# Fewer weight loads in LoRA A, a second postponed FFN and a reordered start, in a quantised FFN kernel on one core

## The chip, the cores and the metric

The kernel runs on one core of a Trainium2 chip. The metric is the device time of one execution in microseconds, the median of several; lower is better. The engines are named as in the profile: PE is TensorE (PEld its weight loads), DVE is VectorE, ACT is ScalarE, POOL is GpSimd, SP is SyncE, which here only issues DMAs. SPq and ACTq are the DMA issues of these two.

## What is computed

```python
# x: (128, 32, 512), one LoRA expert per batch row of 32 tokens
def lora_add(base, inp, A, B):                       # rank 16, SCALE 0.5
    t = jnp.einsum('bri,bni->bnr', A[idx], inp)
    return base + jnp.einsum('bor,bnr->bno', B[idx], t) * SCALE
gate = lora_add(x @ W_gate.T, x, A_gate, B_gate)     # 512 -> 1376
up   = lora_add(x @ W_up.T, x, A_up, B_up)
act  = jax.nn.silu(gate) * up
y    = lora_add(act @ W_down.T, act, A_down, B_down) # 1376 -> 512
# then a ternary FFN on y; bitlinear = (row-quantised to 8 bits) @ (weight / mean|w| rounded to -1, 0, 1)
h    = jnp.square(jax.nn.relu(bitlinear(y, w_gate))) * bitlinear(y, w_up)
out  = x + bitlinear(h, w_down)
```

## The kernel before

The 4096 tokens are worked in 16 chunks of 256 tokens (two tiles of 128 rows, eight batch rows of 32 tokens). A chunk i goes through two stages. In the LoRA stage its f32 data and weights are each split into a high and a low f16 half, and a product is three f16 matmuls (`split_products`, L554 to L557: hi·hi, hi·lo, lo·hi). The 1376 outputs of gate and up are worked in 11 tiles (the last has 96 columns), two tiles to a pair: "p 0" to "p 5". A pair is its dense part (`dense_pair`, four half tiles of 12 matmuls of 256 columns) and its LoRA B part (`lora_tile`, L595: four matmuls of 64 columns for each half tile, from `b_gu`). Then follow `down` for row tile 0 and for row tile 1 (33 matmuls of 512 columns each, weights `wd_both`), `lora_a_down` between them (L734: for each of 11 k tiles and three products, four matmuls whose outputs are 32 rows, one for each group of two batch rows, so four column groups of the array), `lora_a` of the next chunk (24 matmuls of 128 columns), `turn_t_gu` (L575) and `down_lora` (L745). In the FFN stage, which runs one chunk behind, a chunk has six blocks "f 0" to "f 5" (L626, L628, weights `w3_area`, activations `qT`) and two `ffn_down` (L752).

In the steady loop (chunks 3 to 14) `STEPS` interleaves p and f steps on four pairs of PSUM banks, so that ACT and DVE work on one pair of banks while PE fills another. The FFN weights are read twice from HBM: once for their mean absolute value (`abs_sum`, ACT L908), and again to be rounded (`ternary_round` on DVE L1269, `ternary_sign` on ACT L897). Until this is done no FFN step can run, so the FFN of chunk 0 is kept: its `q` stays turned in `qT_kept` and its six blocks run in the tail, before those of chunk 15. Chunk 2 has an order of its own, `THIRD_STEPS`, where three f steps come late and in a row, with the rounding between them.

LoRA A's result passes through DVE: `t_d_lanes` (L1161 to L1170) and `t_gu_rows` (L1145 to L1155) mask it, split it and lay it out, PE turns it (L575), and `tst_gu_copy` (L1175) brings it back. LoRA B's weights are gathered by SP (`gather_b` into `b_raw`), split by ACT (`b_hi`, L880 and L888) and DVE (`b_lo`, L1113), and then spread by SP (`spread_b_gu`, L407) into three lanes of `b_gu`. PE waits for these spreads with `s_bgu` ahead of a chunk's first LoRA B matmul. At the end of chunks 0 and 1 PE does the dense part of the next chunk's pair 0 ahead of that wait.

Every engine and each DMA issue queue runs in program order, and semaphores hold the order between engines. In the first chunk, ACT's queue also issues the loads of the weight pieces (14 of gate and up, then 6 of down), SP's the gathers and spreads.

## Time and profile before

| | us |
|---|---|
| median of 3 runs | 1075.18 (1074.82 to 1075.69) |
| the profiled execution | 1074.31 |
| its span, first to last instruction | 1072.5 |
| PE busy | 1040.7 (97%) |
| PE weight loads busy | 737.0 (69%) |
| DVE busy | 600.8 (56%) |
| ACT busy | 368.8 (34%) |
| POOL busy | 133.0 (12%) |
| one turn of the steady loop (from one start of `down` to the next) | 64.57 |

So 1.8 us lie outside the span. PE's busy time counts each matmul with its modelled end, and matmuls overlap; what a stretch of PE costs is read from the distance between the starts of two instructions, not from the durations. The granted clock of the whole execution is 0.994 of 2.4 GHz.

### The profile page before, as it was taken

The page shows a single profiled execution, that of the slowest core. Times are in us where ns is not written, and L with a number is a line of the kernel's source. Part 1 is how long each engine was busy: PE and PEld are TensorE (multiplying, and loading weights), DVE is VectorE, ACT ScalarE, POOL GpSimd, SP SyncE. Part 2 cuts the span into 40 slices and gives each one's busy share as a digit, 9 for nine tenths or more (in the row PEclk, how much of TensorE's full clock was granted, in tenths as well). Part 3 has the DMA queues.
Part 4 walks back from the last instruction along what each step waited for, and adds up shares of the span by engine and source line. Part 5 has one row for each costly group of instructions (what it writes and reads, how often), then busy time and mean ns, then how long its engine had stood idle before and what let it go on. Part 6 is the DMA issues. An engine that isn't in the chain of part 4 may idle for free.

```text
span 1072.5 us, 26614 instructions
## 1 busy us (share of the span) xinstructions
PE 1040.7 (97%) x10453; PEld 737.0 (69%) x10453; DVE 600.8 (56%) x1308; ACT 368.8 (34%) x487; POOL 133.0 (12%) x103
## 2 busy tenths in 40 slices
PE   6799989999999999999999999999999999999997
PEld 5668666776858667586776858668586776857643
DVE  5854757375473745638275473645628365373556
ACT  4556453151321514224151322504224151332334
POOL 1202020010111102011010111102011010111103
PEclk9899998999999999999999999999999999999999
DMA  9998974453446434454443445434454354443123
GB/s 306 330 370 207 271 196 127 118 157 91 108 125 156 128 84 129 118 152 125 115 152 88 115 125 152 132 84 114 129 157 125 102 151 96 121 125 92 35 54 80
DMA packets 138072, 151.34 MB, mean 141 GB/s; under 512 B 71569, under 2 KB 111122, under 8 KB 136114
## 3 DMA queue, kind: packets, MB, share of 16 engines
q1 hardware_dynamic: 123778, 123.19, 43.2%
q10 hardware_dynamic: 14256, 27.63, 7.7%
q8 instruction: 26, 0.43, 0.2%
q14 instruction: 12, 0.10, 0.0%
HBM read 87.16 MB, written 8.39 MB: 89 GB/s over the span
## 4 chain that ended last, share of the span: by engine, by line
issue 75%; POOL 9%; PE 9%; DMA 3%; DVE 2%; ACT 1%; SPq 1%; ACTq 0%; POOLq 0%; DVEq 0%
POOL act_area L1464 9%; PE ps_o L555 1%; PE ps_o L556 1%; PE ps_o L557 1%; DMA b_gu<-b_lo 1%; PE ps_u L752 1%; DMA w_area<-in_wgT 1%; DMA w_area<-in_wuT 1%; PE ps_g L734 0%; PE ps_g L626 0%; PE ps_u L628 0%; DVE wsum L1392 0%; SPq L416 0%; PE ps_u L556 0%; PE ps_g L556 0%
## 5 line engine op out<-in xcount | busy, mean ns | idle before, releaser
L1464 POOL TENSOR_TENSOR act_area<-gact,act_area 128x512 f16<-128x512 f32 x96 | 118.5, 1234 | 885.7 <-DVE act_area L1208 885.7
L1205 DVE SCALAR_TENSOR_TENSOR gact<-ps_u,gact 128x512 f32<-128x512 f32 x64 | 43.8, 685 | 193.3 <-ACT gact L921 193.3
L555 PE MATMUL ps_g<-x_hi,wg_hi 128*128 128x256 f16 (+1 forms) x508 | 139.5, 275 | 9.1 <-DVE wg_lo L1113 8.6
L556 PE MATMUL ps_g<-x_lo,wg_hi 128*128 128x256 f16 (+1 forms) x508 | 139.5, 275 | 0.0
L557 PE MATMUL ps_g<-x_hi,wg_lo 128*128 128x256 f16 (+1 forms) x508 | 139.4, 274 | 0.0
L555 PE MATMUL ps_u<-x_hi,wu_hi 128*128 128x256 f16 (+1 forms) x508 | 138.9, 274 | 0.0
L556 PE MATMUL ps_u<-x_lo,wu_hi 128*128 128x256 f16 (+1 forms) x508 | 138.8, 273 | 0.0
L557 PE MATMUL ps_u<-x_hi,wu_lo 128*128 128x256 f16 (+1 forms) x508 | 138.8, 273 | 0.0
L555 PE MATMUL ps_o<-wd_both,act_area 128*128 128x512 f16 (+1 forms) x352 | 133.6, 380 | 2.5 <-POOL act_area L1464 1.0
L557 PE MATMUL ps_o<-wd_both,act_area 128*128 128x512 f16 (+1 forms) x352 | 133.4, 379 | 0.0
L556 PE MATMUL ps_o<-wd_both,act_area 128*128 128x512 f16 (+1 forms) x352 | 133.3, 379 | 0.0
L921 ACT ACTIVATE gact<-ps_g 128x512 f32<-128x512 f32 x64 | 37.8, 592 | 256.8 <-PE ps_u L595 255.9
L626 PE MATMUL ps_g<-w_area,qT 128*128 128x512 bf16 (+1 forms) x240 | 86.7, 364 | 5.0 <-DVE gact L1205 3.2
L628 PE MATMUL ps_u<-w_area,qT 128*128 128x512 bf16 (+1 forms) x240 | 86.7, 364 | 0.0
L912 ACT ACTIVATE rbuf<-ps_o,small 128x512 f32<-128x512 f32 x32 | 24.9, 777 | 172.8 <-DVE small L1191 172.8
L1113 DVE SCALAR_TENSOR_TENSOR b_lo<-b_raw,b_hi 128x3264 f16<-128x3264 f32 (+2 forms) x17 | 57.1, 3357 | 27.7 <-ACT b_hi L888 27.6
L752 PE MATMUL ps_u<-w_area,qhT_area 128*128 128x512 bf16 (+1 forms) x308 | 69.0, 379 | 0.0
L941 ACT ACTIVATE stage<-stage,small 128x1376 f32<-128x1376 f32 x28 | 43.0, 1536 | 74.2 <-DVE small L1231 74.2
L555 PEld LDWEIGHTS ps_o<-wd_both,act_area 128*128 128x128 f16 (+1 forms) x352 | 34.5, 98 | 45.1 <-POOL act_area L1464 7.2
L555 PEld LDWEIGHTS ps_g<-x_hi,wg_hi 128*128 128x128 f16 (+1 forms) x508 | 50.3, 99 | 19.2 <-issue 9.4
L557 PEld LDWEIGHTS ps_o<-wd_both,act_area 128*128 128x128 f16 (+1 forms) x352 | 34.3, 98 | 41.7
L556 PEld LDWEIGHTS ps_o<-wd_both,act_area 128*128 128x128 f16 (+1 forms) x352 | 34.5, 98 | 37.8
(203 smaller groups left out, 2133.6 us busy)
## 6 DMA issues: line engine op xcount, KB each, us to landing
b_raw<-in_b_all SPq DMA_DIRECT2D x120, 204.0 KB, 3.9
b_gu<-b_hi SPq DMA_DIRECT2D x30, 688.0 KB, 5.5
qhT_area<-in_a_d_all SPq DMA_DIRECT2D x128, 88.0 KB, 2.1
b_gu<-b_lo SPq DMA_DIRECT2D x15, 688.0 KB, 8.3
x_stage<-in_xc SPq DMA_DIRECT2D x16, 512.0 KB, 3.6
xres<-in_x SPq DMA_DIRECT2D x30, 256.0 KB, 2.8
out<-xres SPq DMA_DIRECT2D x30, 256.0 KB, 2.6
x_stage<-in_a_gu_all SPq DMA_DIRECT2D x112, 64.0 KB, 2.6
```

Source lines behind the costliest of these rows:

```text
L555: pe.matmul(psum_out, l_hi, r_hi, start=first, stop=False)
L556: pe.matmul(psum_out, l_hi, r_lo, start=False, stop=False)
L557: return pe.matmul(psum_out, l_lo, r_hi, start=False, stop=last)
L626: pe.matmul(gate[:, 0:c1 - c0], turned[:, s, k, :], w3g[:, k, c0:c1], start=(k == 0), stop=(k == KH - 1))
L628: mm = pe.matmul(up[:, 0:c1 - c0], turned[:, s, k, :], w3u[:, k, c0:c1], start=(k == 0), stop=(k == KH - 1))
L752: mm = pe.matmul(to[:, :], turned[0:K, k, :], w3d[0:K, k, :], start=(k == 0), stop=(k == KF - 1))
L912: nc.scalar.activation(yq[:, s], ps_o[s][:, :], ACT.Identity, bias=magic[:, :], scale=dscale[:, s:s + 1]).then_inc(s_yr, 1)
L921: nc.scalar.activation(gact[0:M, p % 2, 0:n].rearrange("p a n -> p (a n)"), banks[bank][0][0:M, 0:n * CH], ACT.Silu, scale=gate_unscale).t ...
L941: nc.scalar.activation(h, h, ACT.Identity, bias=magic[:, :], scale=hscale[:, c:c + 1]).then_inc(s_hr, 1)
L1113: return v.scalar_tensor_tensor(out=dst, in0=src, scalar=scale, in1=hi, op0=ALU.mult, op1=ALU.subtract)
L1205: v.scalar_tensor_tensor(out=a, in0=banks[bank][1][0:M, 0:n * CH], scalar=gate_unscale * ACT_SCALE, in1=a, op0=ALU.mult, op1=ALU.mult).the ...
L1464: nc.gpsimd.tensor_tensor(act_lo[0:M, 2 * p:2 * p + n].rearrange("p a n -> p (a n)"), gact[0:M, p % 2, 0:n].rearrange("p a n -> p (a n)"), ...
```

## The change

LoRA A is written with other matmuls. For the down projection, the high and low halves of the activations lie side by side as one moving operand of 128 columns, so that each high weight tile is loaded once; the products that belong together are added afterwards on DVE. 132 matmuls become 88 (44 of 128 columns, 44 of 64). For gate and up the stationary operand is now 64 tokens, with two column groups: 24 matmuls of 128 x 128 become 16 of 64 x 128 and 16 of 64 x 64. `t_d_lanes` and `t_gu_rows` gain a copy and an addition each. The last gate and up tile is worked with 128 instead of 96 columns (it reads 32 columns of what lies behind it; those outputs are not used), and in SBUF it now lies ahead of the others.

The FFNs of chunks 0 and 1 are kept, so the tail has 18 blocks and 6 downs instead of 12 and 4. Chunk 2 has no f steps any more: it runs the order of chunk 1 (`LONE_STEPS`), with the rounding of the FFN weights spread over it. The absolute sums of the FFN weights are spread over chunk 1 as a whole. `THIRD_STEPS` is gone.

At the start, ACT's queue issues the load of x first and SP's those of weight pieces 0 and 1, behind the index row. PE runs 30 matmuls on a constant tile, and begins the first tile with the products that need only the high halves. The loads of down's weights, down's LoRA A and down's LoRA B come behind the gate and up work. At the end of chunk 0 both `down` rows come together and the dense parts of pairs 0 and 1 of chunk 1 are done ahead. The tail turns the last `q` by DMA, not on PE, and mixes three of the downs between the blocks.

```diff
-        TAIL = [(True, n) for n in range(FSTEPS)] + [(False, n) for n in range(FSTEPS)]
+        TAIL = [(n, t) for n in (0, 1, None) for t in range(FSTEPS)]
+        TAIL_DOWN = {9: 0, 12: 1, 15: 2}
...
-        ABS_FIRST = 7
-        ABS_SECOND = [(7, 8, 9, 10), (11, 12, 13, 14), (15, 16, 17, 18, 19), (), (), ()]
-        ROUND_LATER = [THIRD[0:2], THIRD[2:6], THIRD[6:10]]
-        ROUND_THIRD = [THIRD[10:12], THIRD[12:14], THIRD[14:16], THIRD[16:20], (), ()]
+        ABS_FIRST, ABS_AHEAD = 4, 8
+        ABS_SECOND = [(0,), (1,), (2, 3, 4), (5, 6), (7, 8), (9, 10)]
+        ABS_LATER, ABS_THIRD = range(11, 18), range(18, NP)
+        ROUND_THIRD = [THIRD[0:0], THIRD[0:4], THIRD[4:6], THIRD[6:8], THIRD[8:11], THIRD[11:13]]
+        ROUND_LATER = [THIRD[13:16], THIRD[16:NP]]
...
             def lora_a(i):
                 for s in range(TILES):
-                    rows = slice(P * s, P * s + P)
                     for k in range(KH):
-                        a = [a_gu[:, h, TBAT * s:TBAT * s + TBAT, k, :] for h in range(2)]
-                        mm = split_products(ps_x[:, s * P:(s + 1) * P], x_hi[:, k, rows], x_lo[:, k, rows],
-                                            a[0], a[1], k == 0, k == KH - 1)
+                        for h in (0, 1) if k == 0 else (1, 0):
+                            for j in range(2):
+                                g = 2 * s + j
+                                own = slice(g * TG, (g + 1) * TG)
+                                to = ps_x[j * TG:(j + 1) * TG, s * P:(s + 1) * P]
+                                if h == 0:
+                                    mm = pe.matmul(to, x_hi[:, k, own], a_gu[:, :, 2 * g:2 * g + 2, k, :],
+                                                   start=(k == 0), stop=(k == KH - 1))
+                                else:
+                                    pe.matmul(to[:, 0:TG], x_lo[:, k, own], a_gu[:, 0, 2 * g:2 * g + 2, k, :],
+                                              start=False, stop=False)
...
+            def raise_clock():
+                pe.wait_ge(s_ones, 1)
+                some = ones.bitcast(F16)
+                for _ in range(30):
+                    pe.matmul(ps_o[1][:, 0:2 * P], some[:, 0:P], some, start=True, stop=True)
...
-            def lora_a_down(i, beside=True):
+            def lora_a_down(i, bank, beside=True):
...
-                    for n, (h, act_half) in enumerate(((0, act_hi), (0, act_lo), (1, act_hi))):
+                    for h in (0, 1) if k == 0 else (1, 0):
                         for g in range(GRP):
-                            mm = pe.matmul(ps_g[0][g * RT:(g + 1) * RT, 0:TG],
-                                           a_d[0:K, h, 2 * g:2 * g + 2, :, k].rearrange("p b r -> p (b r)"),
-                                           act_half[0:K, k, g * TG:(g + 1) * TG],
-                                           start=(k == 0 and n == 0), stop=(k == KF - 1 and n == 2))
+                            own = slice(g * TG, (g + 1) * TG)
+                            to = bank[g * RT:(g + 1) * RT, 0:2 * TG]
+                            a = a_d[0:K, h, 2 * g:2 * g + 2, :, k].rearrange("p b r -> p (b r)")
+                            if h == 0:
+                                mm = pe.matmul(to, a, act_both[0:K, :, k, own], start=(k == 0), stop=(k == KF - 1))
+                            else:
+                                pe.matmul(to[:, 0:TG], a, act_hi[0:K, k, own], start=False, stop=False)
...
+                if not beside and i == 0:
+                    down(i, 1)
+                    lora_a_down(i, ps_t, beside)
+                    lora_a(i + 1)
+                    dense_pair(0, 0)
+                    down_lora(i)
+                    dense_half(1, 1, 0)
+                    turn_t_gu(i + 1)
+                    dense_half(1, 1, 1)
+                    return
...
             def first_body():
                 for n, bank in enumerate(b for _, _, b in FIRST_STEPS):
                     silu(0, n, bank, fresh=True)
+                    if n == 1:
+                        for m in range(NGU, NGU + 4):
+                            load_piece(0, m)
                     if n == 2:
-                        a_d_hi(0, first=True)
-                        for m in range(4):
-                            weight_hi(NGU + m)
+                        for m in range(NGU + 4, NP):
+                            load_piece(0, m)
                     if n == 4:
-                        weight_hi(NGU + 4)
-                        weight_hi(NGU + 5)
+                        weight_hi(NGU)
+                for m in range(NGU + 1, NP):
+                    weight_hi(m)
+                a_d_hi(0, first=True)
```

Three places show how instructions move. The first is PE in the steady loop, at LoRA A of down (`ps_g`) and LoRA A of the next chunk (`ps_x`); 32x64 is 32 output rows by 64 columns. Before:

```order
L734 MATMUL ps_g<-act_area,a_d 32x64 x132
...
L555 MATMUL ps_x<-a_gu,x_hi 128x128
L556 MATMUL ps_x<-a_gu,x_hi 128x128
L557 MATMUL ps_x<-a_gu,x_lo 128x128
```

And after:

```order
L842 MATMUL ps_g<-act_area,a_d 32x128 x4
L844 MATMUL ps_g<-act_area,a_d 32x64 x4
...
L639 MATMUL ps_x<-a_gu,x_hi 64x128 x2
L642 MATMUL ps_x<-a_gu,x_lo 64x64 x4
```

The down part now alternates four wide and four narrow matmuls for each k tile, and the other part works in two column groups.

The second is DVE at the end of the second chunk (chunk 1), from the split of x for the next chunk to LoRA A's rows. Before:

```order
L1113 SCALAR_TENSOR_TENSOR x_lo<-x_stage,x_hi 128x1024
L1113 SCALAR_TENSOR_TENSOR b_lo<-b_raw,b_hi 128x3264
L1269 TENSOR_SCALAR stage<-stage,small 128x1024 x2
L1269 TENSOR_SCALAR stage<-stage,small 128x512 x2
L1161 SCALAR_TENSOR_TENSOR t_d<-ps_g,mask_d 128x64
```

After, from LoRA A's rows to the copy of the turned ones:

```order
L1271 COPY gact<-ps_x 128x128
L1273 TENSOR_TENSOR gact<-ps_x,gact 128x128
L1275 SCALAR_TENSOR_TENSOR gact<-gact,mask 128x128
L1283 CAST gact<-gact 128x32x3 x2
L1287 TENSOR_TENSOR gact<-gact 128x32 x2
L1283 CAST gact<-gact 128x32x3 x2
L1287 TENSOR_TENSOR gact<-gact 128x32 x2
L1237 SCALAR_TENSOR_TENSOR b_lo<-b_raw,b_hi 128x3264
L1311 COPY tst_gu<-ps_x 128x512
```

The low half of B moved from ahead of LoRA A's rows to behind them, in chunk 1 and in chunk 2.

The third is ACT in the first chunk, where the silu of a pair is `gact<-ps_g` and the loads of down's weights are `in_wdT`. Before:

```order
L880 ACTIVATE b_hi<-b_raw 128x1728
L853 DMA stage<-in_wdT 128x2x512
L853 DMA w_area<-in_wdT 128x2x512
L892 ACTIVATE wg_hi<-stage 128x384
L892 ACTIVATE wu_hi<-stage 128x384
L853 DMA w_area<-in_wdT 128x2x512 x3
L853 DMA w_area<-in_wdT 96x512
L921 ACTIVATE gact<-ps_g 128x512 x2
```

After:

```order
L999 ACTIVATE b_hi<-b_raw 128x1728
L1011 ACTIVATE wg_hi<-stage 128x384
L1011 ACTIVATE wu_hi<-stage 128x384
L1040 ACTIVATE gact<-ps_g 128x512 x2
L972 DMA stage<-in_wdT 128x2x512
L972 DMA w_area<-in_wdT 128x2x512 x3
L1040 ACTIVATE gact<-ps_o 128x512
L972 DMA w_area<-in_wdT 128x2x512
```

The loads of down's weights moved behind the first two silus.

## Rows read from the trace of the kernel before

**Rows 1.** Page, busy us of each engine, share of the span, instructions

```profile
PE 1040.7 (97%) x10453; PEld 737.0 (69%) x10453; DVE 600.8 (56%) x1308; ACT 368.8 (34%) x487; POOL 133.0 (12%) x103
```

**Rows 2.** Waits of PE: out and line, releaser, us in total, times, longest

```profile
PE ps_g L555 <- DVE wg_lo L1113: 8.6, 1, 8.6
PE ps_t L595 <- DMA b_gu<-b_lo: 5.3, 1, 5.3
PE ps_g L626 <- DVE gact L1205: 3.2, 1, 3.2
PE ps_g L595 <- DMA b_gu<-b_lo: 1.4, 1, 1.4
...
PE ps_o L555 <- POOL act_area L1464: 1.0, 2, 0.8
PE ps_o L555 <- DVE stage L1214: 0.8, 1, 0.8
```

**Rows 3.** Windows: length, busy us of PE, PEld, DVE, ACT, POOL, clock, DMA share, GB/s

```profile
40.00:50.00 10.00, 4.70 (x54) 4.24 (x52) 7.67 (x8) 7.04 (x8) 1.12 (x2) 0.68 1.12 299
160.00:170.00 10.00, 9.42 (x50) 7.23 (x51) 7.41 (x8) 6.07 (x8) 0.94 (x1) 0.68 0.35 139
```

**Rows 4.** Timeline of PE, first chunk: start, us, line, operation, out<-in, count, [idle before]

```profile
8.81 0.42 PE L556 MATMUL ps_g<-x_lo,wg_hi 128*128 128x256 f16 x1
9.02 0.42 PE L557 MATMUL ps_g<-x_hi,wg_lo 128*128 128x256 f16 x1
...
13.05 0.27 PE L556 MATMUL ps_u<-x_lo,wu_hi 128*128 128x256 f16 x1
13.16 0.27 PE L557 MATMUL ps_u<-x_hi,wu_lo 128*128 128x256 f16 x1
```

**Rows 5.** Timeline of PE, steady loop, LoRA A of down and of the next chunk

```profile
243.83 2.18 PE L734 MATMUL ps_g<-act_area,a_d 128*32 128x64 f16 x132
245.94 0.23 PE L555 MATMUL ps_x<-a_gu,x_hi 128*128 128x128 f16 x1
...
247.29 0.38 PE L555 MATMUL ps_o<-wd_both,act_area 128*128 128x512 f16 x1
...
254.42 0.39 PE L575 MATMUL ps_x<-id,texp_gu 128*128 128x128 f16 x4
```

**Rows 6.** Timeline of PE, LoRA B with 96 columns and with 128

```profile
229.98 0.33 PE L595 MATMUL ps_o<-tst_gu,b_gu 128*96 128x64 f16 x4
230.15 0.29 PE L555 MATMUL ps_o<-x_hi,wu_hi 128*96 128x256 f16 x1
...
128.29 0.28 PE L595 MATMUL ps_g<-tst_gu,b_gu 128*128 128x64 f16 x4
128.40 0.28 PE L595 MATMUL ps_u<-tst_gu,b_gu 128*128 128x64 f16 x4
```

**Rows 7.** Timeline of DVE and SP, first chunk

```profile
18.17 1.22 DVE L1113 SCALAR_TENSOR_TENSOR a_gu<-w_area,a_gu 128x1024 f16<-128x1024 f32 x1
25.36 1.75 DVE L1113 SCALAR_TENSOR_TENSOR b_lo<-b_raw,b_hi 128x1536 f16<-128x1536 f32 x1
...
34.96 1.03 SPq L407 DMA_DIRECT2D b_gu<-b_lo  x1
```

**Rows 8.** Landing of one spread: issued at 112.93, few other transfers

```profile
b_gu<-b_lo SPq DMA_DIRECT2D x1, 688.0 KB, 5.0
```

**Rows 9.** Timeline of DVE, steady loop, between LoRA A and its turn

```profile
250.93 0.30 DVE L1155 TENSOR_TENSOR texp_gu<-t_gu,texp_gu 128x64 f16<-128x64 f32 x1
```

**Rows 10.** Timeline of the tail: ACT, DVE, PE

```profile
1055.74 1.53 ACT L1072 ACTIVATE stage<-stage,small 128x1376 f32<-128x1376 f32 x1 [1.39 <-DVE small L1413]
1058.45 0.69 DVE L1389 TENSOR_TENSOR stage<-ps_u,gact 128x512 f32<-128x512 f32 x1 [0.27 <-ACT gact L1065]
1064.38 2.54 PE L752 MATMUL ps_t<-w_area,qhT_area 128*128 128x512 bf16 x11 [0.21 <-DVE wu_lo L1242]
1066.75 2.54 PE L752 MATMUL ps_x<-w_area,qhT_area 128*128 128x512 bf16 x11
```

724 lines of the change are left out of this document (411 added, 313 removed).

## The prediction

> **What bounds the kernel now.** I read the page's busy times first, then the waits of PE, then the windows with the granted clock, then PE's timeline by the distance between starts. PE is busy for 1040.7 of 1072.5 us [rows 1]; no other engine is above 56%, so what counts is how much work PE has and where it stands still. Its waits lie at the start (8.6 us), at the end of the first chunk's spreads (5.3 and 1.4), and in chunk 2 (3.2) [rows 2]. Two of them cost twice: in the windows behind the 5.3 and the 3.2 us the granted clock is 0.68 [rows 3]. The reader should see that the steady loop, 12 of 16 chunks, has no wait worth naming. So LoRA A, which is PE work in each chunk, is worth as much as the start and the waits together.
>
> **LoRA A of down, 16 times.** The 132 matmuls take from 243.83 to 245.94, 2.11 us [rows 5]: 33 rounds of four column groups, 64 ns a round. 64 columns at full speed are 27 ns, so columns are not what sets a round. The loads are: four matmuls behind loads of 96 columns take 0.17 us (229.98 to 230.15), behind loads of 128 columns 0.11 us (128.29 to 128.40) [rows 6]. A narrow load thus costs some 42 ns for 96 columns, 0.44 ns a column, and four loads of 32 columns 56 ns, which is nearly the round. If the round stays load-bound, the 22 rounds of the new form take 22 x 64 = 1.41 us, the 128-column ones too, since 53 ns of columns fit under the loads. That saves 0.70; I take 0.64, as some 0.2 of the 2.11 is going in and out of the group mode and stays.
>
> **LoRA A of gate and up, 16 times.** Its 24 matmuls of 128 columns take 1.35 us (245.94 to 247.29 [rows 5]), 56 ns each, of which 53 are columns. The new form has 16 rounds of two loads of 64 columns, by the same 0.44 ns a column 56 ns a round: 0.90 us. It is now in a column mode as well, so there is one more change of mode on the way out, which I put at 0.15 from the in and out above. Saved: 0.28, bounds 0.05 (the rounds pay for their columns too) and 0.44 (no price for the mode).
>
> First what the rows show of loads in column groups: 64 ns a round where 27 ns are columns [rows 5]. The Trainium skill, page "TensorE: Matmul & The Clock Gate", section "The mechanism", states that a weight load overlaps matmuls in flight only when it goes to another row group; the page "TensorEngine Tiling (Array Packing)", section "Key Properties", that a change of tiling mode drains the engine. By the first, load and columns add up, which the row allows as well, and that is the first rival below; by the second the mode price above is right in kind.
>
> **The last tile, 16 times.** Its two groups of LoRA B go from 0.17 to 0.11 us [rows 6]: 0.11 a chunk. The dense part is bound by 256 columns either way.
>
> Sum for a chunk: 0.64 + 0.28 + 0.11 = 1.03 us, times 16 is **16.5 us**. What could be next: LoRA A's rows on DVE are ready at 250.93, PE turns them at 254.42 [rows 5, 9]. The additions and copies on DVE cost some 1.1 us at 0.2 to 0.3 us each, and PE comes about 0.3 us sooner, so 2 of the 3.5 us remain.
>
> **The start.** Before, PE begins at 8.64 and runs at half clock up to about 12.8: 0.21 us from start to start against 0.11 at 13.05 [rows 4], which loses 2.0. After, the 30 dummy matmuls (6 us at half clock) end at about 6.7, when the high halves are there, and PE runs on at full clock. But it is then fed by the DVE halves: pairs 0 and 1 end at about 17.6 (21.1 before), and LoRA A waits for the low half of `a_gu`, 18.17 + 1.22 = 19.4 [rows 7]. Next, the rows of t_gu are now behind `b_lo` (1.75 us [rows 7]), so the turn falls at 27.6 and pair 3 starts at 28.4, only 0.3 us sooner than before. Then DVE runs through to the low half of the last piece, about 1 us later than before, and pair 4 starts at 35.7.
>
> Now the 5.3 us: the spread issued at 34.96 [rows 7] shared the DMA engines with 2.8 MB of down's weights; these now come later, so it lands before PE wants it at 41. Gate and up end at 44.7. Down then goes at DVE's pace for the splits (1.2 us a piece of two k tiles against 1.28 on PE), with some 1.5 us of waiting; both downs end at 60.7, LoRA A's at 63.2, two dense pairs (10.5 us), down's LoRA and the turn at 75.1 with 0.5 waiting for t_gu. The low spread of B is issued at about 69.6 and lands 7 to 8 us later in traffic, at 77.6. Before, PE took up LoRA B at 77.9 with one dense pair (5.24 us) less behind it. Of these 5.5 us, 1.3 are counted above (one LoRA A of down, two of the other, the last tile), which leaves 4.2. I take off 1.0 for a clock that may fall in one of three gaps of 2 to 2.5 us (behind the 5.3 us wait a fall cost 1.8 by the starts), so **3.2 us**; bounds 0 and 5.2.
>
> **Chunks 1 to 3.** Chunk 2's waits of 3.2, 0.8 and 0.8 us [rows 2] go, and the half clock behind them (clock 0.68 in a window of 10 us [rows 3], 2.9 us by the starts): 7.5 us. In their place chunks 1 and 2 have the low half of B behind LoRA A's rows. From the end of down's LoRA A: 3.4 us for t_d, 2.9 for t_gu, 3.55 for `b_lo`, and 5.0 to land with few other transfers [rows 8], 14.9 us. PE has LoRA A, a down, the turn, LoRA B of down and a dense pair to do: 14.4. So 0.5 us of waiting each, up to 2 with the weights' second and third reading in the way; I take 2.0 for both. Gain: **5.5 us**, bounds 3.5 and 7.5. Rounding is spread so thin that no load of it is waited for long.
>
> **The tail.** Rows of three blocks take 6.05 us where ACT and DVE wait for each other (ACT waits 1.39 for the scale before it rounds, DVE for the relu behind it [rows 10]), PE alone 4.63. The three downs mixed in (1064.38 to 1066.75, 2.37 us each [rows 10]) fill this from block 9 on. Against that, rows 1 and 2 lose their 1.4 each, down 0 waits some 1.6 for POOL's rounding and the transpose behind it, and after the last block PE has two downs (4.7) under a chain of 5.4 us and then 1.5 for ACT's copy. In sum 5.9 us of standing still against 7.0, and the turn of the last q (0.45) is gone: **1.6 us**. One more FFN in the tail is moved work, not added. Bounds -1 and 3.
>
> **Sum.** 16.5 + 3.2 + 5.5 + 1.6 = 26.8 us. 1074.31 - 26.8 = 1047.5 against the profiled execution, which ran 0.9 below the median of 1075.18; against the median it is 1048.4. Between the two, I forecast 1048.0.
>
> **Rivals.** (1) Loads in a column group don't hide behind their own group's matmul. Then a round of 128 columns costs 64 + 27 = 91 ns: down's part is 11 x (64 + 91) = 1.71 us and saves 0.40, less 0.05; the other part 8 x (56 + 83) = 1.11 plus the mode and saves 0.05. 0.51 a chunk, 8.2 in all: 8.3 less than above, 1056.3. For it: a round is 64 ns and 64 - 27 = 37 ns could be the load alone. Against: the loads by the 96-column rows already fill the round. 0.2.
> (2) The start and chunks 1 to 3 give back what they gain: the DVE chain (`b_lo` later) or a low clock costs 7 us more, and chunks 0 to 3 gain almost nothing. Then 1055.0. For it: DMA share is 1.1 in the window at 40 us [rows 3], so each load moved behind another delays something. Against: 2.8 MB do move from in front of a wait to behind it. 0.12.
> (3) Slower: DVE's rows of t_gu become the bound in each chunk. They are written in runs of three f16 from a broadcast source, which no row shows. With 2 us of room, it begins to cost when the seven operations together take 2 us more than I gave them, and the kernel is slower than before when they take 3.8 us more, 0.5 us each on top of 0.25. Then PE waits at the turn, 15 times, and with 4.5 us more it is 15 x 2.5 = 37.5 us, 1085.5. 0.04.
> (4) The change does not do what it says, the 64-row groups don't run side by side: 16 x (53 + 27) = 1.28 us and the mode, no gain there, 4.5 less in all: 1052.5. 0.09.
> The forecast has 0.55.
>
> **Range and chances.** Best case: LoRA A 1.25 a chunk, no fall of the clock, no wait for B: 7 us less, 1041.0, which is unlikely as a whole. The range 1043 to 1058 takes in rivals 1, 2 and 4 and leaves out the slower one and the ends. What a measurement can tell from no change is about 0.2%, 2 us. Faster 0.95, same 0.01, slower 0.04.
>
> **What would show it.** LoRA A of down as 88 matmuls in 1.4 to 1.5 us (1.7 for rival 1); the other part in 1.0 to 1.1 us from its first start to the down behind it; a steady turn of 63.5 us. No wait on `b_gu` of 5 us in the first chunk, one of 2 to 3 us at about 75, two small ones in chunks 2 and 3. PE at full clock from its first real matmul. No wait of PE for silu's product in the chunk that rounds the weights. It is wrong if the loop's turn stays above 64.2, or if PE waits at the turn of t_gu in each chunk.

## The result, and the profile after

| | before | after |
|---|---|---|
| median | 1075.0 us (4 runs, 1073.4 to 1075.7) | 1066.0 us (4 runs, 1064.5 to 1066.8) |
| profiled execution | 1074.31 us, span 1072.5 | 1066.22 us, span 1064.4 |
| one turn of the steady loop | 64.57 us | 63.43 us |

The ratio is 0.9917 (95% interval 0.9900 to 0.9934): 9 us faster, where 27 were forecast. 1066.0 lies above the forecast range of 1043 to 1058.

The page after, its busy times and the slices with the clock, against [rows 1]:

```profile
span 1064.4 us, 25467 instructions
PE 1027.6 (97%) x9899; PEld 712.7 (67%) x9899; DVE 608.3 (57%) x1356; ACT 367.1 (34%) x486; POOL 143.8 (14%) x104
...
PEclk9899898999999999999999999999999999999999
```

PE has 13.1 us less to do and the span is only 8.1 shorter, so PE stands still more than before; the clock row has three 8s in the first seven slices. The waits of PE after, against [rows 2] (engine and tile, who released it: us in total, times, longest):

```profile
PE ps_o L621 <- POOL act_area L1622: 17.0, 16, 6.9
PE ps_x L650 <- DVE gact L1287: 5.4, 2, 2.9
PE ps_o L621 <- DVE wd_both L1237: 2.1, 2, 1.3
PE ps_g L669 <- DMA b_gu<-b_lo: 1.7, 1, 1.7
```

The 5.3 us wait for B in the first chunk is gone as forecast. The first row is new: down waits for POOL's low half of silu's product. A short wait of that kind was there before (1.0 in all); 17.0 was in no step of the forecast. The second is the turn of LoRA A, twice, behind DVE.

Waits of PE are given in the text as the distance of two starts less the matmul's own time at full clock, 0.1 to 0.2 more than the number in a row's brackets.

To see where the time went, the program is cut at three starts of `down` that both kernels have. Chunk 2's FFN work of before stands in the tail after: six blocks and two downs, 13.9 us by their columns at full clock, which the table takes out of the tail and adds to the second stretch. (By the starts in a steady turn they take 14.4, which would move 0.5 us of gain from the second stretch to the last.) The forecast column adds up the terms of the prediction for the same stretches.

| stretch | before | after | gained | forecast |
|---|---|---|---|---|
| start to `down` of chunk 1 | 104.4 | 105.0 | -0.6 | 4.5 |
| to `down` of chunk 3 | 132.2 | 124.6 + 13.9 | -6.3 | 7.6 |
| to `down` of chunk 15, twelve turns | 774.6 | 760.9 | 13.7 | 12.4 |
| to the end | 61.3 | 73.9 - 13.9 | 1.3 | 2.3 |
| sum | 1072.5 | 1064.4 | 8.1 | 26.8 |

So the steady loop gives a little more than forecast, the tail a little less, and nearly all of the miss lies in chunks 0 to 3. In the steady loop, PE's timeline at LoRA A shows the two new forms, against [rows 5]:

```profile
300.26 0.28 PE L842 MATMUL ps_g<-act_area,a_d 128*32 128x128 f16 x4
...
300.46 0.27 PE L842 MATMUL ps_g<-act_area,a_d 128*32 128x128 f16 x4
...
300.58 0.27 PE L842 MATMUL ps_g<-act_area,a_d 128*32 128x128 f16 x4
...
301.77 0.25 PE L639 MATMUL ps_x<-a_gu,x_hi 128*64 128x128 f16 x2
...
302.59 0.39 PE L621 MATMUL ps_o<-wd_both,act_area 128*128 128x512 f16 x1
```

Down's LoRA A takes 301.77 - 300.26 = 1.51 us (2.11 before, 1.47 forecast), a k tile of two rounds 0.12 us. The other takes 0.82 (1.35 before, 1.07 forecast). DVE has the rows ready at 308.2 and PE turns them at 309.73, so 1.5 us of room remain.

Now the new wait. Chunk 1, PE and then the engines behind it:

```profile
111.26 0.38 PE L623 MATMUL ps_o<-wd_both,act_area 128*128 128x512 f16 x1
116.82 0.61 PE L621 MATMUL ps_o<-wd_both,act_area 96*128 96x512 f16 x1 [5.18 <-POOL act_area L1622]
```

```profile
103.71 0.58 ACT L1040 ACTIVATE gact<-ps_g 128x512 f32<-128x512 f32 x1
110.03 2.92 ACT L1007 ACTIVATE b_hi<-b_raw 128x3264 f16<-128x3264 f32 x1 [5.74 <-DMA b_raw<-in_b_all]
...
113.47 1.04 ACT L1027 ACTIVATE w_area<-w_area 128x1024 f32<-128x1024 f32 x1
...
114.51 0.36 ACT L1040 ACTIVATE gact<-ps_t 96x256 f32<-96x256 f32 x1
```

PE finished the last pair of gate and up at 105.0. Its silu stands on ACT behind `b_hi_next(2)`, which waits for a gather of B, and behind two absolute sums; it runs at 114.51. Before, the same order stood there (`b_hi_next(2)` behind silu of pair 4) and cost nothing: the gather was issued at 89.2 and had landed when ACT came to it at 101.88. After, SP issues it at 95.73 and the loads for the sums share the DMA engines with it. Chunk 2, the same in another form:

```profile
167.86 0.39 PE L621 MATMUL ps_o<-wd_both,act_area 128*128 128x512 f16 x1 [1.21 <-POOL act_area L1622]
...
168.95 0.38 PE L623 MATMUL ps_o<-wd_both,act_area 128*128 128x512 f16 x1
176.22 0.61 PE L621 MATMUL ps_o<-wd_both,act_area 96*128 96x512 f16 x1 [6.89 <-POOL act_area L1622]
```

```profile
168.12 0.72 ACT L1016 ACTIVATE w_area<-stage,small 128x512 bf16<-128x512 f32 x1 [2.70 <-DVE stage L1405]
...
169.61 1.15 ACT L1016 ACTIVATE w_area<-stage,small 128x1024 bf16<-128x1024 f32 x1 [0.77 <-DVE stage L1405]
...
171.23 1.15 ACT L1016 ACTIVATE w_area<-stage,small 128x1024 bf16<-128x1024 f32 x1 [0.47 <-ACT w_area L1016]
...
172.88 0.38 ACT L1040 ACTIVATE gact<-ps_t 96x256 f32<-96x256 f32 x1 [0.51 <-ACT w_area L1016]
```

Three signs of the rounding stand ahead of the last silu, and the first two wait for DVE. Behind both waits the granted clock falls, as windows show (start:end, length, busy times, then PEclk and the DMA share):

```profile
24.00:34.00 10.00, 6.66 (x37) 4.84 (x38) 9.06 (x19) 5.11 (x6) 0.00 (x0) 0.66 0.79 268
74.00:84.00 10.00, 5.89 (x42) 4.30 (x39) 7.09 (x25) 1.55 (x2) 0.00 (x0) 0.83 0.98 355
116.00:126.00 10.00, 9.18 (x143) 5.34 (x144) 7.08 (x30) 6.79 (x12) 0.77 (x1) 0.71 0.40 160
175.00:185.00 10.00, 8.78 (x144) 5.04 (x145) 8.73 (x32) 7.24 (x6) 1.16 (x1) 0.76 0.54 168
```

The last two windows are those behind the two waits. The first two are behind the turn of chunk 0 and at the end of chunk 0, where the granted clock is low as well. Before, it fell behind 5.3 and 3.2 us of waiting [rows 3].

### The profile page after: what moved, and what is told of

Read it like the earlier page. It is cut to its first block, busy times and chain, and to the rows that moved or that the text cites. A ratio compares the mean times of both kernels' runs of the same rounds, so it can differ in the third digit from the quotient of the medians.

```text
span 1064.4 us, 25467 instructions
## 1 busy us (share of the span) xinstructions
PE 1027.6 (97%) x9899; PEld 712.7 (67%) x9899; DVE 608.3 (57%) x1356; ACT 367.1 (34%) x486; POOL 143.8 (14%) x104
## 4 chain that ended last, share of the span: by engine, by line
issue 74%; PE 11%; POOL 10%; DMA 2%; DVE 2%; ACT 1%; ACTq 0%; POOLq 0%; DVEq 0%
POOL act_area L1622 9%; PE ps_o L621 1%; PE ps_o L623 1%; PE ps_o L622 1%; PE ps_u L859 1%; DMA w_area<-in_wgT 1%; DMA w_area<-in_wuT 1%; PE ps_g L704 1%; PE ps_u L706 1%; PE ps_x L859 0%; PE ps_t L859 0%; POOL wg_lo L1637 0%; PE ps_g L621 0%; PE ps_u L622 0%; PE ps_u L623 0%
## 5 line engine op out<-in xcount | busy, mean ns | idle before, releaser
L1622 POOL TENSOR_TENSOR act_area<-gact,act_area 128x512 f16<-128x512 f32 x96 | 124.4, 1296 | 859.2 <-DVE act_area L1344 859.2
L621 PE MATMUL ps_g<-x_hi,wg_hi 128*128 128x256 f16 x504 | 138.1, 274 | 0.5 <-DVE gact L1341 0.5
L623 PE MATMUL ps_g<-x_hi,wg_lo 128*128 128x256 f16 x504 | 138.0, 274 | 0.0
L622 PE MATMUL ps_g<-x_lo,wg_hi 128*128 128x256 f16 x504 | 138.0, 274 | 0.0
L621 PE MATMUL ps_u<-x_hi,wu_hi 128*128 128x256 f16 x504 | 137.5, 273 | 0.0
L623 PE MATMUL ps_u<-x_hi,wu_lo 128*128 128x256 f16 x504 | 137.4, 273 | 0.0
L622 PE MATMUL ps_u<-x_lo,wu_hi 128*128 128x256 f16 x504 | 137.4, 273 | 0.0
L704 PE MATMUL ps_g<-w_area,qT 128*128 128x512 bf16 (+1 forms) x224 | 80.4, 362 | 0.0
L706 PE MATMUL ps_u<-w_area,qT 128*128 128x512 bf16 (+1 forms) x224 | 80.3, 361 | 0.0
L621 PEld LDWEIGHTS ps_g<-x_hi,wg_hi 128*128 128x128 f16 x504 | 49.5, 98 | 10.9 <-issue 1.2
```

Of the source, the lines that this page charges most:

```text
L621: pe.matmul(psum_out, l_hi, r_hi, start=first, stop=False)
L622: pe.matmul(psum_out, l_hi, r_lo, start=False, stop=False)
L623: return pe.matmul(psum_out, l_lo, r_hi, start=False, stop=last)
L704: pe.matmul(gate[:, 0:c1 - c0], turned[:, s, k, :], w3g[:, k, c0:c1], start=(k == 0), stop=(k == KH - 1))
L706: mm = pe.matmul(up[:, 0:c1 - c0], turned[:, s, k, :], w3u[:, k, c0:c1], start=(k == 0), stop=(k == KH - 1))
L1622: nc.gpsimd.tensor_tensor(act_lo[0:M, 2 * p:2 * p + n].rearrange("p a n -> p (a n)"), gact[0:M, p % 2, 0:n].rearrange("p a n -> p (a n)"), ...
```

## The experiments

Every kernel ran beside the kernel before. The start and chunk 1 differ between executions of one kernel (the wait in chunk 1 was 4.7 to 10.1 us in the profiles of the kernels that keep its order), so medians less than 2 us apart are not told apart here, and the verdicts rest on the traces too. The median of the kernel before moved from 1073.8 to 1075.4 us between the sets of runs. Each kernel has one trace, of one execution. Times are medians; "after" is 1066.0.

### e1_silu: silu of the last pair first in chunk 1

```diff
                 for _, n, bank in LONE_STEPS:
-                    abs_next(ABS_SECOND[n])
+                    if n < PAIRS - 1:
+                        abs_next(ABS_SECOND[n])
                     silu(1, n, bank)
...
-                    if n == 4:
-                        b_hi_next(2)
+                abs_next(ABS_SECOND[PAIRS - 1])
+                b_hi_next(2)
                 abs_next(ABS_LATER)
```

> One edit to the changed kernel (1066.0 us): in chunk 1, ACT takes silu of the last pair ahead of the absolute sums and of b_hi for chunk 2. Theory A (ACT's place is the cause): silu waits there only because b_hi waits 5.74 us for the gather of b_raw (it lands at 110.03). Then PE's wait of 5.35 us at 111.26 goes, and with it the half clock behind it (granted clock 0.71 in the 10 us after it, some 2.9 us): 7 to 8.5 us less, 1058 to 1059, no wait over 0.5 us in down of chunk 1. Rival B (the wait only moves): b_hi, b_lo and the spread of B for chunk 2 come no sooner, so PE waits at b_gu some 8 us sooner than before and the time stays within 2 us of 1066.

Measured: 1061.9 us (1059.8 to 1063.3), 4.1 less. ACT, in the trace of this run:

```profile
104.65 0.38 ACT L1040 ACTIVATE gact<-ps_t 96x256 f32<-96x256 f32 x1 [2.26 <-PE ps_x L669]
...
108.70 2.92 ACT L1007 ACTIVATE b_hi<-b_raw 128x3264 f16<-128x3264 f32 x1 [2.02 <-DMA b_raw<-in_b_all]
```

Down of chunk 1 runs through, from 104.5 to LoRA A at 111.7. The wait was ACT's order: theory A holds for the cause. Its size does not: 7 to 8.5 us were expected, the profiled executions differ by 6.5 and the medians by 4.1; PE now waits 1.4 us for `x_lo` behind it.

### e2_round and e3_round_b: rounding behind the last silu in chunk 2

```diff
-ROUND_THIRD = [THIRD[0:0], THIRD[0:4], THIRD[4:6], THIRD[6:8], THIRD[8:11], THIRD[11:13]]
+ROUND_THIRD = [THIRD[0:0], THIRD[0:4], THIRD[4:6], THIRD[6:8], THIRD[8:8], THIRD[8:13]]
```

> One edit to the changed kernel (1066.0 us): in chunk 2, the three pieces that are rounded between pairs 4 and 5 are rounded behind pair 5. Theory A: the last silu was held up by the three signs on ACT ahead of it, so PE's wait of 7.06 us at 168.95 goes with the half clock behind it (0.76 in 10 us, 2.4 us): 8 to 9.5 us less, 1057 to 1058. Rival B (the wait moves to B): ACT still splits B for chunk 3 only behind eight pieces (181.9 before), the low spread still lands near 193, and PE, which now wants it at about 185, waits for b_gu some 7 to 8 us: 0 to 2 us less, 1064 to 1066. I hold B for likelier.

e3_round_b has this too, and on ACT:

```diff
+                    if n == 5:
+                        b_hi_next(3)
                     for m in ROUND_THIRD[n]:
                         ternary(m)
                 for m in ROUND_LATER[0]:
                     ternary(m)
-                b_hi_next(3)
```

> The edit of the run before this one, and b_hi for chunk 3 directly behind the last silu of chunk 2 on ACT, ahead of the rounding. Both theories of that run agree here if rounding itself is not late: b_hi at 167 to 170, b_lo behind LoRA A's rows at 180, the spread lands at 185, PE waits for nothing over 1.5 us in chunk 2: 8 to 9.5 us less than 1066.0, 1056.5 to 1058. If instead the rounding is bound by its own loads and every sign is late (rival C), the FFN blocks of chunk 3 wait for w3_area and the gain is under 4 us.

Measured: 1063.5 (1061.9 to 1065.4) and 1062.5 us (1061.2 to 1065.6). Neither theory of the first fits: the wait of 7.06 us became 2.7, not zero, and PE waits only 0.7 us for B. The second gains 3.5 in place of 8. What holds the rest is on POOL, in the trace of e3_round_b, beside DVE:

```profile
165.17 3.76 POOL L1623 TENSOR_TENSOR act_area<-gact,act_area 96x256 f16<-96x256 f32 x1 [0.23 <-DVE act_area L1345]
```

```profile
165.02 1.80 DVE L1406 TENSOR_SCALAR stage<-stage,small 128x512 f32<-128x512 f32 x3
...
167.73 0.68 DVE L1260 TENSOR_SCALAR x_hi<-x_stage 128x1024 f16<-128x1024 f32 x1
```

The same subtraction takes 0.67 us in the steady loop. Here it ends at 168.93, in a stretch from 161.65 to 170 in which no gap of DVE is over 0.04 us.

### e4_rows: LoRA A's rows earlier at the start

```diff
-            weight_lo(8)
             dve.wait_ge(s_const, 48)
-            b_lo_part(1, *B_RANGES[0])
             t_gu_rows(0, 0)
             t_gu_rows(0, 1)
+            weight_lo(8)
+            b_lo_part(1, *B_RANGES[0])
             tst_gu_copy(0)
```

> One edit to the changed kernel (1066.0 us): at the start DVE makes LoRA A's rows for chunk 0 ahead of the low half of weight piece 8 and of B, while it stood idle from 17.3 to 21.3 us. Theory A: the turn at 26.8 is late only for its place on DVE, so the wait of 3.1 and most of 0.9 us go, and the half clock of 28 to 33 us (granted 0.66, 2.5 us by the distance of the starts): down of chunk 0 begins at 42 to 44 in place of 48.2 and the whole is 4 to 6 us shorter, 1060 to 1062. Rival B: the loads of the weights and of down bound the start, PE waits for a later piece instead, and the gain is under 2 us.

Measured: 1066.5 us (1062.7 to 1068.8). The turn falls at 23.7 and its wait is gone, but PE then waits 1.9 us for the first low spread of B and 1.2 for silu's product, and down of chunk 0 begins at 45.5, where e2 and e3 have it without this edit (45.3, 45.5). By the time this is rival B, and PE does wait for later pieces instead; that the loads set the pace of the start is not shown by it. In the trace down of chunk 1 begins at 102.7, sooner than in the eight kernels that leave the gather and LoRA A's rows where the change has them (the kernel after, e1, e2, e3, e6, e7, e8 and e11: 103.5 to 107.7). So the edit may be worth 1 to 2 us, which a wait of 10.1 us in chunk 1, untouched by it, hides in this execution.

### e5_gather: B for chunk 1 gathered early

```diff
+            spread_b_d((0, 2), b_hi)
+            spread_b_d((1,), b_lo)
+            nxt = experts(1)
+            gather_b(nxt)
             sp.wait_ge(s_whi, NGU + 1)
             gather_a_d(expert)
...
-            spread_b_d((0, 2), b_hi)
-            spread_b_d((1,), b_lo)
-            gather_b(expert)
```

On ACT `b_hi_next(1)` stands ahead of `a_gu_hi(1)`, on DVE `b_lo_part(3)` ahead of `a_gu_lo(1)`, and SP waits for the low half of `a_gu` ahead of the next gather of down's LoRA A.

> The changed kernel (1066.0 us) with one chain moved: the gather of B for chunk 1 is issued right behind the last spread of chunk 0 (at about 37 us, 60.0 before), ACT makes its b_hi ahead of a_gu's, DVE its b_lo ahead of a_gu's low half, so LoRA A's rows no longer stand behind b_lo. Theory A: at the end of chunk 0 PE waits 2.63 us for those rows and 1.89 for the low spread of B only because that gather starts at 60; both waits go, with the partial half clock behind them (0.83 in 10 us): 4.5 to 6 us less, 1060 to 1061.5. Rival B: 1.6 MB more on the DMA engines at 37 to 43 us hold up down's weights; down of chunk 0 begins or runs more than 2 us later and the gain is under 2 us. The wait of chunk 1 (5.35 us here, 4.7 to 10.1 in three runs so far) is untouched and makes 2 to 3 us of noise either way.

The chain that it takes apart, in the trace of the kernel after: SP, ACT, DVE and PE at the end of chunk 0.

```profile
60.02 5.39 SPq L458 DMA_DIRECT2D b_raw<-in_b_all  x8
72.16 1.48 SPq L463 DMA_DIRECT2D b_gu<-b_hi  x2
75.71 0.53 SPq L463 DMA_DIRECT2D b_gu<-b_lo  x1
```

```profile
69.16 2.92 ACT L1007 ACTIVATE b_hi<-b_raw 128x3264 f16<-128x3264 f32 x1 [8.17 <-DMA b_raw<-in_b_all]
```

```profile
72.12 3.56 DVE L1237 SCALAR_TENSOR_TENSOR b_lo<-b_raw,b_hi 128x3264 f16<-128x3264 f32 x1 [2.72 <-ACT b_hi L1007]
75.59 0.29 DVE L1271 COPY gact<-ps_x 128x128 f32<-128x128 f32 x1
```

```profile
77.89 0.61 PE L650 MATMUL ps_x<-id,gact 128*128 128x128 f16 x4 [2.47 <-DVE gact L1287]
```

Measured: 1059.6 us (1056.3 to 1067.9; the profiled execution is the 1067.9, with a wait of 10.1 us in chunk 1), 6.4 less. Both waits are gone: the low spread is issued at 65.40, the turn falls at 77.15 behind PE's own work, LoRA B at 79.99, and the granted clock from 74 to 84 us is 1.00 in place of 0.83. Down of chunk 0 waits 2.0 us longer for its low weights, as the rival said, and down of chunk 1 still begins 3.7 us sooner, at 101.3. How much of this is the edit's own is less sure: over all traces down of chunk 1 begins at 103.5 to 107.7 (middle 104.7) in the eight kernels named under e4, and at 101.3 to 104.2 (middle 102.8) in the five with this edit, about 2 us apart. Where the rest of the medians' 6.4 us lies is not shown, as the execution with the trace is the slowest of the five.

### e6_cols: what bounds a round

```diff
-                                pe.matmul(to[:, 0:TG], a, act_hi[0:K, k, own], start=False, stop=False)
+                                pe.matmul(to, a, act_both[0:K, :, k, own], start=False, stop=False)
```

> The changed kernel with one size changed: in LoRA A of down the 44 matmuls with the low weights stream 128 columns in place of 64 (the product low by low is added, which leaves the result as it is). It asks what bounds a round. Theory A (the loads bound it): 88 matmuls stay at 1.51 us, a turn of the steady loop stays at 63.43, 1066 within 2. Rival B (columns are paid beside the loads): 11 rounds x 64 columns / 2.4 GHz = 0.29 us more, 1.80 us, a turn of 63.72, 1070.7.

```profile
304.46 0.28 PE L842 MATMUL ps_g<-act_area,a_d 128*32 128x128 f16 x4
...
304.69 0.24 PE L842 MATMUL ps_g<-act_area,a_d 128*32 128x128 f16 x4
304.75 0.24 PE L844 MATMUL ps_g<-act_area,a_d 128*32 128x128 f16 x4
...
305.98 0.25 PE L639 MATMUL ps_x<-a_gu,x_hi 128*64 128x128 f16 x2
```

Measured: 1.52 us for the 88 matmuls, a turn of 63.44 us; 1067.9 (1066.5 to 1070.5). Twice the columns cost nothing in the loop, a round is 0.06 us either way: the moving columns don't bound it but are hidden under what does, theory A. The median's 1.9 us more lie ahead of the loop (a wait of 7.8 us in chunk 1), not in LoRA A.

This run does not tell whether the loaded columns or the number of loads set the 0.06 us. LoRA A of gate and up does, in the trace of the kernel after, where a round also loads 128 columns, but in two loads and not in four:

```profile
302.26 0.23 PE L639 MATMUL ps_x<-a_gu,x_hi 128*64 128x128 f16 x2
302.32 0.20 PE L642 MATMUL ps_x<-a_gu,x_lo 128*64 128x64 f16 x2
302.35 0.23 PE L639 MATMUL ps_x<-a_gu,x_hi 128*64 128x128 f16 x2
```

A wide round takes 0.06 us and a narrow one 0.03, 0.09 for a k tile, near the 80 ns of its columns at full clock. So 128 loaded columns cost at most some 45 ns a round here, against 60 in four groups of 32. The number of loads, or the width of the group, counts beside the loaded columns, and one price of 0.44 ns a loaded column does not fit both.

### e7_nodummy: without the matmuls on a constant tile

```diff
-            raise_clock()
             for n in range(1 + KEPT):
                 body(n)
```

> The changed kernel without the 30 matmuls on a constant tile at the start. Theory A (the start is bound by the loads and by DVE, not by PE's clock): PE runs its first 2 to 4 us at half clock, but the turn still falls near 26.8 us, where PE waited 3.1 us for LoRA A's rows, and down of chunk 0 begins where it did, 45.3 to 48.2 us: 1066 within 1.5. Rival B: PE never gets back the 2.0 us of half clock, 1068.

Measured: 1065.9 us (1064.8 to 1067.9). The turn falls at 26.75 (26.82 with them) and down of chunk 0 at 47.1. What PE gains by the clock at 7 us it waits away at the turn.

### e8_chunks: the rounding still later

```diff
-ROUND_THIRD = [THIRD[0:0], THIRD[0:4], THIRD[4:6], THIRD[6:8], THIRD[8:11], THIRD[11:13]]
-ROUND_LATER = [THIRD[13:16], THIRD[16:NP]]
+ROUND_THIRD = [THIRD[0:0], THIRD[0:4], THIRD[4:6], THIRD[6:7], THIRD[7:8], THIRD[8:8]]
+ROUND_LATER = [THIRD[8:12], THIRD[12:NP]]
```

With the edit of e1 and `b_hi_next(3)` as in e3.

> Chunks 1 and 2 together: silu of the last pair ahead of the sums and b_hi in chunk 1; in chunk 2 one piece is rounded behind each of pairs 3 and 4 and none behind pair 5, b_hi for chunk 3 directly behind the last silu, eight further pieces behind LoRA A's rows. Two runs before left 1.4 and 2.7 us of waiting for POOL in chunk 2, where POOL's subtraction for the last tile took 3.76 us beside four rounding operations of DVE, and takes 0.67 alone. Theory A (DVE's rounding blocks POOL, and the signs hold up silu): with the rounding behind the x split both waits fall under 1 us together, down of chunk 2 runs through in 7.2 to 8.2 us: 1066.0 - 4.1 (the first run) - 7 to 9 = 1053 to 1055. Rival B: x_hi and x_lo block POOL as the rounding did, 2 us remain: 1056 to 1057. Rival C: the rounding is now too late, PE waits in chunk 3 for w3_area or for silu's product: above 1058.

Measured: 1061.2 us (1059.1 to 1063.3): rival C by its time, though PE waits for neither of the two things that it named. Down of chunk 2 has one wait of 2.5 us left, but PE waits 1.5 us for B and 2.8 for y's rounding on ACT (`y_round`, behind eight signs) at the start of chunk 3.

### e10_lora_only: LoRA A alone, on the kernel before

The functions `lora_a`, `lora_a_down`, `t_gu_rows` and the first half of `t_d_lanes` are those of the change; nothing else of it is there.

> The kernel before with one part of the change alone: LoRA A of down and of gate and up in their new forms, with the sums on DVE (the order of everything else, one kept FFN, the old start and chunk 2 stay; the last tile too). In the two profiles LoRA A takes 2.33 us a chunk in place of 3.46 (1.51 + 0.82 against 2.11 + 1.35). Theory A (LoRA A is all of the gain, and the rest of the change costs 9 us): 15 x 1.13 + 0.60 = 17.6 us less, 1057 to 1058, clearly below the whole change at 1066. Rival B (the waits for B at 41 and 76 us and for the rounding in chunk 2 swallow what chunks 0 to 2 gain): 12 to 13 turns only, 1060 to 1061. Rival C (the rest of the change gains as forecast and LoRA A gives half, its rows on DVE being late): 1066 or above.

Measured: 1060.3 us (1058.4 to 1060.7), ratio 0.9863 (0.9848 to 0.9878): rival B. Twelve turns give 13.7, and the waits for B at 40 us (6.1 us, 5.5 before) and 74 us (2.7, 1.6 before) swallow what chunk 0 gains. One part of the change alone is 5.8 us faster than the whole. Between the same marks as above, the two differ in one stretch: `down` of chunk 1 to `down` of chunk 3 takes 129.9 us here and 138.5 in the kernel after (8.6 us), the ends 105.0 and 105.0, and 60.8 and 60.0.

### e11_alo: DVE waits for POOL

e3_round_b, and on DVE in chunk 2:

```diff
+                    if n == PAIRS - 1:
+                        dve.wait_ge(s_alo, PAIRS * 3)
                     for m in ROUND_THIRD[n]:
                         ternary_round(m)
                 split_x(3)
```

> The third run again (rounding behind the last silu of chunk 2, b_hi for chunk 3 ahead of it, 1062.5 us) with one wait added: DVE rounds only when POOL's subtraction for the last tile is done. Theory A (DVE's rounding blocks POOL): the subtraction falls from 3.76 us to 0.7, PE's wait of 2.69 us in down falls under 0.8, DVE gives up 0.7 us: 1.5 to 3 us less, 1059.5 to 1061. Rival B (POOL is slow for another reason, its 96 partitions or the traffic): it stays above 2 us and the time above 1062.

Measured: 1066.0 us (1065.3 to 1068.5). The mechanism is right: the subtraction takes 0.67 us, as in the loop, and PE's wait of 2.7 us in down is gone. But the median is 3.5 worse than that of e3: the rounding and the x split behind it come later, and PE waits 2.1 us for `x_lo` and 2.2 for the turn. At the end of chunk 2 DVE is what is late, not POOL. The trace has 1.5 of the 3.5 us there (`down` of chunk 2 to `down` of chunk 3, 67.9 us against 66.4); the rest lies in chunk 1, which the edit does not touch.

### e9_fixed: the fixes together, with that wait

e1, e3, e5 and e11 in one kernel.

> The changed kernel with all that helped: silu of the last pair first in chunk 1; in chunk 2 rounding behind the last silu and behind POOL's subtraction, b_hi for chunk 3 ahead of the rounding; B for chunk 1 gathered early. If the parts add up (4.1, 3.5, 2.5 and 6.4 us against 1066.0): 1049 to 1052, and no wait of PE over 2 us behind the first chunk. Rival: what one part frees is waited for at the next load of B, as the second run showed, and half is lost: 1054 to 1058.

Measured: 1057.3 us (1055.4 to 1058.4), the rival. The largest wait left is the turn at 176.0, 3.8 us; ahead of it DVE stands at a load of the rounding, in front of `t_d_lanes`:

```profile
168.27 0.75 DVE L1409 TENSOR_SCALAR stage<-stage,small 128x1024 f32<-128x1024 f32 x1 [3.86 <-DMA stage<-in_fdT]
```

### e12_early: the rounding begun earlier

```diff
-        ABS_LATER, ABS_THIRD = range(11, 18), range(18, NP)
-        ROUND_THIRD = [THIRD[0:0], THIRD[0:4], THIRD[4:6], THIRD[6:8], THIRD[8:11], THIRD[11:13]]
-        ROUND_LATER = [THIRD[13:16], THIRD[16:NP]]
+        ABS_LATER, ABS_THIRD = range(11, NP), ()
+        ROUND_THIRD = [THIRD[0:3], THIRD[3:5], THIRD[5:7], THIRD[7:9], THIRD[9:11], THIRD[11:11]]
+        ROUND_LATER = [THIRD[11:13], THIRD[13:NP]]
```

`weight_totals` stands behind pair 0, `weight_sums` ahead of it; with e1, e5 and `b_hi_next(3)` as in e3.

> The fixes of the run before it (silu first in chunk 1, B for chunk 1 gathered early, b_hi for chunk 3 ahead of the rounding, 1057.3 us with a DVE wait that is left out here), and the rounding begun one pair sooner: all absolute sums in chunk 1, the totals behind pair 0 of chunk 2, then 3, 2, 2, 2, 2 and 0 pieces behind the six pairs, 2 ahead of t_d and 7 behind b_lo. Theory A (chunks 2 and 3 are bound by when the rounding starts: whatever its order, from down of chunk 2 to down of chunk 3 took 66.4 to 68.3 us in four runs, and PE's work there is some 61): 4 to 6 us less, 1051 to 1054, x_lo and the turn of chunk 3 waited for under 1 us each. Rival B (signs ahead of a silu hold it up again, ACT and DVE wait for each other at each piece, and PE waits for silu's product at down of chunk 2): 1056 to 1060.

Measured: 1058.4 us (1056.4 to 1059.5): rival B. Two signs ahead of the last silu hold it up again (PE waits 4.0 us for its product), and PE waits 3.0 us for `y_round`, which stands behind the last pieces.

### e13_four and e14_fresh: where the rounding costs nothing

e13_four is e1, e3 and e5 together, without DVE's wait.

> Four fixes on the changed kernel: silu first in chunk 1, rounding behind the last silu in chunk 2, b_hi for chunk 3 ahead of it, B for chunk 1 gathered early; without DVE's wait for POOL, which cost 3.5 us more than it gave. Theory A (the fixes add up where they touch different waits): 1057.3 less what that wait cost, 1053.5 to 1055.5. Rival B (DVE is what is late at the end of chunk 2, and the wait only shifted where PE stands): 1056.5 to 1058.5.

e14_fresh is e13_four with another place for the rounding (on ACT and DVE alike):

```diff
-        ROUND_THIRD = [THIRD[0:0], THIRD[0:4], THIRD[4:6], THIRD[6:8], THIRD[8:8], THIRD[8:13]]
-        ROUND_LATER = [THIRD[13:16], THIRD[16:NP]]
+        ROUND_THIRD = [THIRD[0:0], THIRD[0:4], THIRD[4:6], THIRD[6:8], THIRD[8:8], THIRD[8:11]]
+        ROUND_LATER = [THIRD[11:12], THIRD[12:14]]
+        ROUND_FRESH = [THIRD[14:16], THIRD[16:18], THIRD[18:NP]]
...
                         silu(i, n, bank)
+                        if fresh and n < len(ROUND_FRESH):
+                            for m in ROUND_FRESH[n]:
+                                ternary(m)
```

> The same, but of the twelve pieces that are rounded behind pair 4 of chunk 2 only three stand behind the last silu, one ahead of t_d, two behind b_lo, and the six pieces of down's FFN weights behind pairs 0, 1 and 2 of chunk 3, two each; they are wanted only at the first FFN down. Theory A (the rounding costs PE nothing where no silu or row stands close behind it): x_lo, the turn and y's rounding are waited for under 1 us each, from down of chunk 2 to down of chunk 3 takes 61 to 63 us in place of 66 to 68, 1049.5 to 1052.5. Rival B (ACT and DVE lose the same time in chunk 3, and the silu of its pairs comes late): 65 us or more there, 1054 to 1058.

Measured: 1053.3 us (1052.5 to 1057.3) and 1049.0 (1047.6 to 1051.4; ratio to the kernel before 0.9765, 0.9752 to 0.9779). Both theories A hold, each a little below its range. Without DVE's wait the stretch from `down` of chunk 2 to `down` of chunk 3 is 1.4 us shorter in e13_four than in e9_fixed. From `down` of chunk 2 to `down` of chunk 3 takes 61.4 us in e14_fresh, 66.5 in e13_four, 68.3 in the kernel after. Its longest waits of PE:

```profile
PE ps_o L624 <- DVE wd_both L1245: 7.5, 4, 3.4
PE ps_o L624 <- POOL act_area L1633: 5.3, 14, 1.3
PE ps_x L653 <- DVE gact L1295: 2.5, 1, 2.5
```

Behind chunk 0 no wait over 1.6 us is left, and the windows in which the clock fell after are at 1.00, those at 24 and 74 us too:

```profile
116.00:126.00 10.00, 10.00 (x72) 6.34 (x69) 9.07 (x28) 3.19 (x6) 0.00 (x0) 1.00 0.40 132
175.00:185.00 10.00, 10.00 (x115) 8.86 (x113) 6.61 (x17) 5.36 (x7) 1.60 (x1) 1.00 1.26 247
```

In down of chunk 0 it is worse off than the kernel after: PE waits for the low weights of down four times there, 7.5 us in all (2.1 in the kernel after), and the granted clock falls:

```profile
55.00:65.00 10.00, 7.83 (x23) 2.93 (x24) 8.49 (x6) 6.43 (x5) 0.00 (x0) 0.66 0.67 201
```

e14_fresh is the fastest kernel here, 17 us below the whole change and 25 below the kernel before as it ran beside it (1073.9).

## Why the prediction was wrong, point by point

- **LoRA A and the last tile (16.5 us): the sum a little low, one term mis-sized.** 1.14 us a turn in place of 1.03. Down's part was sized right (1.51 for 1.47). The term for the other part was mis-sized: 0.82 us for 1.07. It priced each of 16 rounds at 56 ns by its loads; they take 0.06 and 0.03 us in turn, about their columns. Eight k tiles of 0.09 us leave some 0.1 for the change of mode, taken at 0.15. The 0.1 us more that down waits for POOL each turn (0.42 of standing still, 0.30 before) was not in the sum.
- **Rival 1 (loads don't hide behind their own group's matmul): refuted** by e6_cols, where 64 more columns in every second round cost nothing (88 matmuls in 1.52 us, 1.51 without). At half clock, in chunk 1 of the kernel after, a k tile of down's LoRA A takes 0.16 us (118.61 to 118.77), which is the 107 + 53 ns of its columns at 1.2 GHz with nothing for the loads. Of the Trainium skill's rule that I weighed for it ("TensorE: Matmul & The Clock Gate", section "The mechanism", a load overlaps matmuls in flight only in another row group), the measurement decides: in this kernel's column groups they overlap.
- **The start (3.2 us): wrong, -0.6 with LoRA A's part in it, where 4.5 was forecast.** The step that failed is "The low spread of B is issued at about 69.6". It was issued at 75.71, since the gather of B, at the end of SP's list, landed only at 69.16, and `b_hi`, `b_lo` and the spread follow one another; the turn stood behind `b_lo` too. e5_gather takes this chain away: 3.7 us up to down of chunk 1 in its trace, about 2 over all traces. Sized wrong beside it: down of chunk 0 begins at 48.2 and not at 44.7, as the clock fell behind the first turn (full clock was forecast from the first real matmul), and it waited 3.3 us in place of 1.5. The dummy matmuls were worth nothing (e7_nodummy), a turn without its wait 1 to 2 us at most (e4_rows). No kernel here gains what was forecast: in e14_fresh, where the chain is gone, down of chunk 1 begins at 104.2, 0.2 us sooner than before. So the chain is a part of the miss, and what else sets the start's pace stays open.
- **Chunks 1 to 3 (5.5 us): wrong, and the main error.** The failing step is "Rounding is spread so thin that no load of it is waited for long", with what follows from it, "No wait of PE for silu's product in the chunk that rounds the weights". Ahead of the last silu of chunk 2 no load was waited for: the last one issued by then landed at 165.79 (issued at 163.44, 2.35 us), and DVE took up the first of the three pieces at 166.71, behind other work. What the step put at nothing is the place of the work: three signs on ACT (3.0 us) with their waits for DVE (2.7 and 0.8) stand in front of that silu, and PE waits 8.4 us in down. e3 leaves 2.7 and 1.4 of it, e14 1.1 and 1.5. For chunk 1 no step was written down at all: `b_hi_next(2)` ahead of the last silu waits for a gather that the change issues 6.5 us later than before; 5.35 us, e1. By the starts of the matmuls behind them, the half clock cost another 1.8 and 1.2 us. The two waits on B that I forecast here, 2.0 us, did not come. That makes 16.8 - 2.0 = 14.8 us, against a miss of 13.9.
- **The tail (1.6 us): within its bounds of -1 and 3, but under half its size**, 0.7 beside LoRA A (1.2 if the moved FFN is taken at 14.4 us). e10 and e14 agree: 60.8 us against 60.1 with the moved FFN taken out.
- **Rival 2** (start and chunks 1 to 3 give back what they gain) named the stretch, with 7 us; it was 19.0. Its reason, each load moved behind another, holds for the start and chunk 1; the order on ACT and DVE is the rest.
- **Rivals 3 and 4** did not occur: DVE's rows leave 1.5 us of room at the turn (2 forecast, with the 3.5 before counted from the start of the last row operation, which takes 0.30), and the 64-row groups run side by side, 16 rounds in 0.82 us.
- **What the second postponed FFN is worth** when it costs no waits can be read from e14_fresh against e10_lora_only: 124.5 against 129.9 us from down of chunk 1 to down of chunk 3, 5.4, with the early gather and the other edits of e14_fresh in it.
- **Is e14_fresh at 1049.0 the forecast of 1048.0 come true?** Only in part. In its profiled execution, the slowest of the five, the four stretches gain 0.2, 7.7, 13.7 and 1.3 us, where 4.5, 7.6, 12.4 and 2.3 were forecast. Chunks 1 to 3 are as forecast once the order on ACT and DVE is mended. The start is not, and that the median still comes so close is in part luck.
